# Plain fp32 projections, a new order of the loop over octets, and feed-forward buffers for every tile

### What is the reference?

```python
q = rope((layernorm(x) @ Wq).reshape(b, n, 32, 16), pos)
k, v = split(ctx @ Wkv)                  # k = rope(k, pos)
attn = softmax(q @ k.T / 4) @ v
x = x + tanh(g_xattn) * (attn @ Wout + bout)
h = gelu(silu(bitlinear(layernorm(x), w1, b1)))
h = layernorm(h) * ln_g + ln_b
x = x + tanh(g_ffn) * bitlinear(h, w2, b2)
# bitlinear: rms norm; rows rounded to 8 bits by their largest entry;
# weights rounded to -1, 0, 1 by the mean of their absolute values
```

### What does the change do?

- The matrices stay as they are loaded. A step of a projection is one fp32 matmul with one bank as its target, in place of three fp32r matmuls; all making of high and low parts of weights, rows, context and attention is gone.
- The keys and the values halves of Wkv are loaded separately. There are seven load buffers in place of four, and an eighth raw chunk lies in the place of the second weight matrix, so the loads of the second matrix wait for nothing.
- In the loop, the output projection of tile b - 1 is issued between the octets of tile b, and the steps of the queries of tile b + 2 are interleaved with weighted values and scores. The keys of tile b + 2 come at the end.
- Rounding and ternary weights move to the second and third turn of the loop and beyond it.
- In the feed-forward there are four hidden buffers and four normalised ones, and the hidden product cycles through four banks. ScalarE's order after the loop changes: GELU and variance of tile 0 come before SiLU of tile 1.

```diff
-        Wqh, Wql = sb("Wqh", [P, KD, D], F32R), sb("Wql", [P, KD, D], F32R)
-        Wkvh, Wkvl = sb("Wkvh", [P, KC, 2 * D], F32R), sb("Wkvl", [P, KC, 2 * D], F32R)
-        Woh, Wol = sb("Woh", [P, KD, D], F32R), sb("Wol", [P, KD, D], F32R)
+        Wq_sb, Wkv_sb, Wo_sb = sb("Wq_sb", [P, KD, D]), sb("Wkv_sb", [P, KC, 2 * D]), sb("Wo_sb", [P, KD, D])
...
-        stage = [sb(f"stage{n}", [P, CW]) for n in range(NW)]
...
+        stage = [sb(f"stage{n}", [P, CW]) for n in range(2 * NW - 1)]
...
-        hid = [m[:, :, :].rearrange("p c n -> p (c n)") for m in (rope_mem, halves_mem)]
+        hid = [m[:, :] for m in stage[1:5]]
         zqT = zqT_mem[:, :].bitcast(BF16).rearrange("p (c n) -> p c n", n=P)
-        z = stage[0:2]
+        z = [m[:, :, :].rearrange("p c n -> p (c n)") for m in (rope_mem, halves_mem, pv_mem)] + [stage[0][:, :]]
...
+        bQ, bH = [bR[3], bR[0], bS[0], bS[1]], [bR[2], bR[1], bR[3], bR[0]]
...
-                def split_terms(dst, hT, lT, Wh, Wl, cols, signal, lo_ready):
-
-                    chunks = len(hT)
-                    terms = [(s, w, c) for s, w in ((hT, Wh), (lT, Wh), (hT, Wl)) for c in range(chunks)]
-                    for n, (s, w, c) in enumerate(terms):
-                        if n == 2 * chunks:
-                            for ready in lo_ready:
-                                pe.wait_ge(ready, 1)
-                        ins = pe.matmul(dst, s[c], w[:, c, cols], start=(n == 0), stop=(n == len(terms) - 1))
-                        if n == len(terms) - 1:
+                def product(dst, lhsT, W, cols, signal):
+
+                    chunks = len(lhsT)
+                    for c in range(chunks):
+                        ins = pe.matmul(dst, lhsT[c], W[:, c, cols], start=(c == 0), stop=(c == chunks - 1))
+                        if c == chunks - 1:
                             ins.then_inc(signal, 1)
                         yield
...
-                def queries_keys(t):
...
+                def queries(t):
+                    pe.wait_ge(s_mat[0], 16)
+                    pe.wait_ge(s_xT, t + 1)
+                    if t == 2:
+                        pe.wait_ge(s_vs, 1)
+                    if t == 3:
+                        pe.wait_ge(s_rope, 5)
...
-                    yield from split_terms(q_bank[t][:, :], [xTh[:, c, :] for c in range(KD)],
-                                           [xTl[:, c, :] for c in range(KD)], Wqh, Wql, slice(0, D), s_q,
-                                           (s_split[0], s_split[4]))
-                    pe.wait_ge(s_hi, 2)
-                    pe.wait_ge(s_cTh, 1)
...
+                    yield from product(k_bank[t][:, :], [cT[:, t, c, :] for c in range(KC)], Wkv_sb, slice(0, D), s_k)
...
+                def out_projection(t):
+                    pe.wait_ge(s_mat[2], 16)
+                    pe.wait_ge(s_aT, t + 1)
+                    yield from product(bO[1][:, :], [aT[:, c, :] for c in range(KD)], Wo_sb, slice(0, D), s_o)
...
-                        at_least(pe, s_silu, NF * t + n - 1)
-                        dst = bR[0] if n % 2 == 0 else bR[3]
-                        pe.matmul(dst[:, :], r3T[32 * n:32 * n + 3, t % 2, :], b1s[32 * n:32 * n + 3, :], start=True,
+                        at_least(pe, s_silu, piece - len(bH) + 1)
...
-                for b in range(NT):
+                for b in range(NT - 1):
                     r, n = b + 1, b + 2
-                    on_r, on_n = r < NT, n < NT
+                    on_n = n < NT
+                    values_next = values(r)
+                    outp = out_projection(b - 1) if b else iter(())
+                    queries_next = queries(n) if on_n else iter(())
                     shifted(b, 0)
-                    if on_r:
-                        some(values(r), 99)
-                        stack_chunk(r, 0)
-                        stack_chunk(r, 1)
+                    if b:
+                        total(b - 1)
+                        attention_transposed(b - 1)
+                    some(values_next, 1)
                     shifted(b, 1)
-                    if on_r:
-                        stack_chunk(r, 2)
-                        stack_chunk(r, 3)
-                    weighted_values(b, 0)
-                    shifted(b, 2)
-                    if on_r:
-                        score(r, 0)
-                    weighted_values(b, 1)
-                    if b in (0, 2):
-                        total(b // 2)
-                    shifted(b, 3)
-                    if on_r:
-                        score(r, 1)
-                    tokens_back(b, 0)
+                    some(values_next, 99)
+                    some(outp, 2)
                     if on_n:
                         rows_transposed(n)
+                    shifted(b, 2)
+                    some(outp, 99)
+                    stack_chunk(r, 0)
+                    stack_chunk(r, 1)
+                    weighted_values(b, 0)
+                    some(queries_next, 1)
+                    shifted(b, 3)
+                    stack_chunk(r, 2)
+                    stack_chunk(r, 3)
+                    weighted_values(b, 1)
+                    some(queries_next, 1)
+                    tokens_back(b, 0)
+                    score(r, 0)
                     weighted_values(b, 2)
-                    if on_r:
-                        score(r, 2)
+                    some(queries_next, 1)
+                    score(r, 1)
                     weighted_values(b, 3)
-                    if on_r:
-                        score(r, 3)
+                    if b == 2:
+                        quantised_row(0)
+                    score(r, 2)
+                    some(queries_next, 99)
+                    score(r, 3)
                     tokens_back(b, 1)
-                    qk = queries_keys(n) if on_n else iter(())
-                    outp = out_projection(b)
-                    some(qk, 12)
-                    if b == NT - 1:
-                        some(hidden(0), NF)
-                    some(outp, 1)
-                    if on_r:
-                        maxima_transposed(r)
-                    some(qk, 99)
-                    some(outp, 99)
-                    if b in (1, 2):
-                        quantised_row(b - 1)
-
+                    maxima_transposed(r)
+                    if on_n:
+                        some(keys(n), 99)
...
-                some(hidden(1), NF)
+                some(hidden(1), 99)
+                some(hidden(2), 99)
                 quantised_row(3)
-                some(hidden(2), NF)
-                some(hidden(3), NF)
                 hidden_rows(0, 0)
                 hidden_rows(0, 1)
-                for t in range(NT):
-                    if t != 1:
-                        later = 1 if t == 0 else t
-                        hidden_rows(later, 0)
-                        hidden_rows(later, 1)
+                some(hidden(3), 99)
+                ffn_out(0, 0)
+                ffn_out(0, 1)
...
+                exponential(last, 0)
+                attention_out(last - 1)
+                exponential(last, 1)
+                exponential(last, 2)
+                exponential(last, 3)
+                values_out(last, 0)
                 values_out(last, 1)
                 silu(0, 0)
                 silu(0, 1)
-                attention_high(last)
+                attention_out(last)
+                ternary(6)
                 silu(0, 2)
                 silu(0, 3)
+                gelu(0)
+                variance(0)
+                ternary(7)
                 silu_row(1)
-                gelu(0)
+                squares(0)
                 gelu(1)
-                variance(0)
                 variance(1)
                 silu_row(2)
-                squares_row(0)
-                squares_row(1)
+                integers_out(0)
                 silu_row(3)
                 gelu(2)
-                integers_out(0)
+                variance(2)
+                squares(1)
                 gelu(3)
-                variance(2)
+                variance(3)
                 integers_out(1)
-                squares_row(2)
-                variance(3)
+                squares(2)
                 integers_out(2)
-                squares_row(3)
+                squares(3)
```

More of the change, by code:

```diff
@@ L137, in build @@
         rden, attn = sb("rden", [P, HEADS]), sb("attn", [P, D])
+        ang, turn, red, redc = (attn[:, NT * NANG * n:NT * NANG * (n + 1)].rearrange("p (t a) -> p t a", t=NT)
+                                for n in range(4))
         table_probe = sb("table_probe", [P, 1])
@@ L248, in _ @@
                 sp.dma_start(rows[:, 0, :], x[0, :, :]).then_inc(s_x[0], 16)
[L249 to L252, removed]
+                sp.dma_start(Wq_sb[:, :, :], Wq).then_inc(s_mat[0], 16)
+                sp.dma_start(cT[:, :, :, :], ctxT).then_inc(s_ctx, 16)
+                sp.dma_start(Wkv_sb[:, :, 0:D], Wkv[:, :, 0:D]).then_inc(s_mat[1], 16)
```

(230 more changed lines are left out.)

394 lines of the change are left out of this document (172 added, 222 removed).

### Where does the old version spend its time?

The page is one execution under the profiler, slowest core; times in us unless marked ns, Lnnn a source line. Parts: engine busy times, 40 slices in busy tenths (PEclk is TensorE's granted clock), DMA queues, the critical chain, the costliest instruction groups (busy, mean ns, idle before and its releaser), DMA issues.

```text
span 243.7 us, 3287 instructions; the slowest of 8 cores (233.2 to 243.7 us)
## 1 busy us (share of the span) xinstructions
PE 159.6 (65%) x1227; PEld 98.4 (40%) x1227; DVE 137.5 (56%) x254; ACT 123.6 (51%) x138; POOL 96.8 (40%) x121
## 2 busy tenths in 40 slices
PE   0186556908849974779583584897908957583864
PEld 0154344607637663557452453525303213331431
DVE  6697958562273642796348534201539943559761
ACT  2650468137553597007947038422399294927510
POOL 3253659419470760028648118000408234013330
PEclk9996775865985999589798577559985597589599
DMA  5979992000008106300000004400000000001011
GB/s 115 296 244 347 214 246 97 0 0 3 0 0 285 65 3 219 125 0 3 3 0 0 4 0 172 175 0 0 0 0 0 3 1 0 0 15 71 0 43 46
DMA packets 3927, 17.01 MB, mean 70 GB/s; under 512 B 828, under 2 KB 828, under 8 KB 2248
## 3 DMA queue, kind: packets, MB, share of 16 engines
q1 hardware_dynamic: 3912, 16.81, 22.1%
HBM read 15.76 MB, written 1.05 MB: 69 GB/s over the span
## 4 chain that ended last, share of the span: by engine, by line
PE 42%; DVE 27%; ACT 13%; issue 10%; POOL 4%; DMA 1%; POOLq 1%; ACTq 0%; SPq 0%; DVEq 0%
PE bank L288 11%; PE bank L471 8%; DVE neg_max L1004 7%; PE bank L349 4%; PE bank L496 4%; PE bank L468 3%; PE bank L401 3%; ACT pv_mem L638 3%; PE bank L362 3%; POOL rope_mem L811 2%; DVE stage L1105 2%; DVE xTl L973 2%; PE bank L382 2%; ACT xn_mem L678 1%; DVE wsum L960 1%
## 5 line engine op out<-in xcount | busy, mean ns | idle before, releaser
L638 ACT ACTIVATE pv_mem<-bank,e_scale 128x1024 f32<-128x1024 f32 x16 | 17.8, 1112 | 13.7 <-PE bank L386 13.7
L471 PE MATMUL bank<-w1T,xqT 128*128 128x512 bf16 x64 | 23.1, 500 | 0.0
L1004 DVE TENSOR_REDUCE neg_max<-bank 128x8 f32<-128x1024 f32 x16 | 19.5, 1221 | 6.2 <-PE bank L362 6.1
L496 PE MATMUL bank<-w2T,zqT_mem 128*128 128x512 bf16 x64 | 17.9, 440 | 2.7 <-ACT zqT_mem L684 2.1
L349 PE MATMUL bank<-identh,halves_mem 128*128 128x128 f16 x128 | 12.1, 270 | 11.2 <-ACT halves_mem L616 6.7
L795 POOL TENSOR_SCALAR stage<-stage,sw 128x2048 f32<-128x2048 f32 x8 | 15.6, 1971 | 8.6 <-DVE sw L969 8.6
L811 POOL TENSOR_TENSOR rope_mem<-rope_mem 128x512 f32<-128x512 f32 x8 | 10.2, 1280 | 19.5 <-DVE rope_mem L992 19.4
L362 PE MATMUL bank<-KT,QT 64*128 64x128 f16 x128 | 6.9, 234 | 14.0 <-DVE neg_max L1004 13.1
L349 PEld LDWEIGHTS bank<-identh,halves_mem 128*128 128x128 f16 x128 | 10.4, 123 | 13.5 <-ACT halves_mem L616 10.8
L382 PE MATMUL bank<-QT,KT 64*128 64x128 f16 x128 | 9.9, 232 | 8.4 <-ACT pv_mem L638 8.4
L973 DVE TENSOR_TENSOR xTl<-bank,xTh 128x512 fp32r<-128x512 f32 x8 | 5.5, 687 | 17.3 <-ACT xTh L649 8.7
(11 more groups left out here) (196 smaller groups left out, 432.2 us busy)
## 6 DMA issues: line engine op xcount, KB each, us to landing
stage<-in_w1T SPq DMA_DIRECT2D x4, 1024.0 KB, 24.0
stage<-in_w2T SPq DMA_DIRECT2D x4, 1024.0 KB, 6.0
rows<-in_x SPq DMA_DIRECT2D x4, 256.0 KB, 12.8
rope_mem<-in_Wq SPq DMA_DIRECT2D x1, 1024.0 KB, 7.4
halves_mem<-in_Wkv SPq DMA_DIRECT2D x1, 1024.0 KB, 12.4
pv_mem<-in_Wout SPq DMA_DIRECT2D x1, 1024.0 KB, 17.5
stage<-in_ln_g SPq DMA_DIRECT2D x1, 1024.0 KB, 4.8
stage<-in_ln_b SPq DMA_DIRECT2D x1, 1024.0 KB, 5.8
```

What stands on the lines that cost most here:

```text
L471: ins = pe.matmul(dst[:, :], xqT[:, t % 2, kc, :], w1T[:, kc, 512 * n:512 * n + 512], start=False, stop=(kc == KD - 1))
L496: ins = pe.matmul(bS[t % 2][:, :], zqT[:, m, :], w2T[:, m, :], start=(m == 0), stop=(m == KF - 1))
L638: act.activation(probs[j % 2], shifted_octet, ACT.Exp, scale=e_scale[:, t:t + 1]).then_inc(s_exp, 1)
L1004: dve.tensor_reduce(neg_max[:, 8 * j:8 * j + 8], score_octet.rearrange("p i (a n) -> p (i a) n", n=P), AX_X, ALU.max, negate=True).then_in ...
```

### How fast was the old version?

| what | value |
| --- | --- |
| time, median of three runs | 245.61 us (243.93 to 246.96) |
| profiled execution | 245.79 us, span of its slowest core 243.7 us |
| TensorE matmuls busy | 159.6 us (65% of the span) |
| TensorE weight loads busy | 98.4 us (40%) |
| VectorE busy | 137.5 us (56%) |
| ScalarE busy | 123.6 us (51%) |
| GpSimd busy | 96.8 us (40%) |
| chain that ended last | TensorE 42%, VectorE 27%, ScalarE 13%, issue 10% |
| mean granted TensorE clock, eight cores | 0.797 to 0.824 |

### What was predicted before the run?

No engine was taken as full; a chain hopping between TensorE, VectorE and ScalarE set the time. The sum was 245.6 - 4.5 - 9 - 10 + 2.5 = 224.6 us; predicted 224 us, range 209 to 243.

### Faster or slower?

Change in run time: -6.7%.

The kernel after takes 230.05 us (median of four, 229.21 to 230.64) against 245.7 us before, a ratio of 0.9335 with a 95% interval of 0.927 to 0.940. That ratio is taken over the fast runs alone; the two medians as they stand give 0.936. The profiled execution took 230.64 us, its span 228.9 us. First the page of after: busy times, then matmuls and granted TensorE clock in 40 equal slices (tenths of the time busy, tenths of the full clock), then the shares of the chain that ended last.

What follows compares the result with a forecast made beforehand.

Steps and rivals of the forecast that it cites:

- TensorE's own work: Projections on TensorE: plain fp32 in place of split matmuls should hardly change its work; set to zero over 48 steps.
- The prediction's prices of a step: Projection step on TensorE: three split matmuls 1.36 to 1.99 us; plain fp32 1.41 us, estimated as four 353 ns transposes.
- The way in which the time could have ended higher: Projections: plain fp32 at 1.9 us a step against 1.4 over 48 steps, only the start's gain left: 265 us; slower 0.11.
- The start: Start: splits of Wq and of the context, 2.35 and 2.10 us, leave VectorE's part of the chain; 4.5 us gone.
- The loop: Tile loop: queries and output projection go between octets, two subtractions a tile drop; 3 us at each of three boundaries, 9 us.
- The feed-forward: After the last SiLU, 35.7 us to the end: a buffer for each tile works earlier tiles off sooner; 10 us gone.
- two more table switches: Feed-forward on ScalarE: more switches between SiLU and GELU give back some 2.5 us.

### Why was the prediction right in its direction and size, and wrong in its places?

The forecast was 224 us, 21.6 us less; measured are 230.05 us, 15.7 us less. **The main cause of the measured gain is the plain arithmetic: with the projections in plain fp32 and everything else in the old order, the kernel took 232.6 us, 13.9 us less than the kernel before beside it (246.4 us). The new order, more buffers and banks together add only some 2.5 us to that (232.6 to 230.05 us).** The 2.5 us is a difference between runs made at different times, over which the kernel before itself moved by 0.8 us (medians of 245.7, 246.4 and 246.5 us). The new order with the splits kept was not run, so what it is worth there is not shown.

About half of the 13.9 us came by the end of the loop: on the slowest cores, which the profiles show, the last exponential started 6.4 us sooner. Here the low parts of rows and attention on VectorE are the one share that was isolated: without those eight subtractions, and with all matmuls of the splits kept (the low terms of the rows are then left out of the result), the old kernel started its last exponential 9.5 us sooner and took 238.7 us, 7.8 us less.

The other half came behind the loop, with a higher granted clock of TensorE (1.00 is always the higher of its two levels, 2.4 GHz, and 0.50 always the lower, 1.2 GHz). From the last exponential to the end of the last sum of attention and rows, the eight cores of the kernel before differ, with the same program. First its slowest core, then core 1 (us, then busy time of TensorE's matmuls and weight loads, VectorE, ScalarE and GpSimd, granted clock, DMA share, GB/s):

```profile
152.20:171.20 19.00, 16.78 (x83) 8.50 (x84) 2.68 (x8) 6.09 (x8) 0.00 (x0) 0.70 0.14 56
```

```profile
148.80:164.40 15.60, 13.38 (x83) 7.64 (x84) 2.69 (x8) 6.11 (x8) 0.00 (x0) 0.90 0.15 47
```

Six cores took 19.0 to 20.5 us there at a clock of 0.65 to 0.70; cores 1 and 7 took 15.6 us at 0.90, for as many matmuls, and ended at 233 us where the others ended at 239 to 244 us. With plain fp32 in the old order all eight took 15.4 to 15.5 us at 0.90 to 0.92. At that clock the split kernel is as fast there as the plain one, so the 3.6 us that the slowest core gained in this stretch, and the 5 us on most others, go with the clock. Another 2.8 us came in the hidden products, from the last sum to the last SiLU, on the slowest core alone: it took 34.4 us at 0.75 before, its neighbours 31.6 to 31.8 us at 0.79 to 0.80, as all eight did with plain fp32. Why plain fp32 brought the higher clock was not tested.

- TensorE's own work was taken as unchanged, but rose a little: the projections kept it busy for 50.2 us before and 55.3 us after, though the mean clock was higher after. The prediction's prices of a step, 1.36 to 1.99 us split and 1.41 us plain, were added from mean record times, which overlap and mix clocks. At full clock eight records took 3.43 us, so one step of two records took 0.86 us, against 3 x 0.25 = 0.76 us for a step of three (twelve fp32r matmuls in 3.03 us). The way in which the time could have ended higher, 1.9 us for a plain fp32 step, did not come.
- The start was to give 4.5 us, from two splits on VectorE. The first rotation came 5.0 us sooner, the right size; but with the splits alone removed it came only 2.6 us sooner, so the rest came with the rest of the change.
- The loop was to give 9 us because queries and output projection would fill waits for exponentials. This step failed. From the first to the last exponential the kernel took 97.1 us before and 94.8 us after, and 91.4 us with plain fp32 in the old order. The projections did not vanish from the path, they moved along it: the four exponentials of tile 1 spread from 10.0 us (first to last start, 84.2 to 94.1) to 16.5 us (67.2 to 83.7), while the gap from there to tile 2 shrank from 22.6 to 13.4 us.
- Not in the sum at all was the stretch from the first rotation to the first exponential, 9.1 us shorter (30.3 to 21.1 us). In the new loop it counts: with the parts of the bias b1 put back ahead of the first exponential the kernel took 238.8 us, 8.7 us more. In the old loop it counted for less: taking the copy of b1 out of the way there brought the first exponential 7.1 us forward and the time only to 243.05 us.
- The feed-forward was to give 10 us for its buffers, less 2.5 us for two more table switches. This step failed in its sign. The switches came as counted (six SiLU and GELU table loads of 1.28 us in place of four), and the earlier tiles were worked off sooner, as forecast: the first result came at 184.5 us instead of 217.5. But the last one gained nothing by it: from the last SiLU to the last result the kernel took 35.6 us before and 44.7 us after, 9 us lost where 7.5 were to be won. One cause is shown: VectorE was programmed to take tile 2 only behind the factors of tile 1, whose squares ScalarE ran at 187.8 us, though VectorE's work for them was done at 177.5 us. Running these squares between the last SiLUs brought tile 2 on VectorE 5.4 us forward and the time to 227.1 us. With that the stretch still took 41.2 us; what the other 5.5 us of the loss come from stays open.

Added up over the milestones, the slowest core gained 5.0 us at the start, 9.1 ahead of the first exponential, 2.3 in the loop, 4.2 from there to the last sum of attention and rows and 3.2 from there to the last SiLU, and lost 9.0 at the end. Only the first of these came as forecast. The misses went in opposite ways, so that the sum held better than its terms was luck. The new order was worth 11.1 us over plain fp32 in the old one until the last SiLU (192.1 to 181.0 us), and 8.5 us of that were given back by the end (36.1 us from there to the last result against 44.7 us).

Taking the hidden product of tile 3 ahead of the transposes of tile 0, with VectorE and ScalarE to match, gave nothing (231.8 us): TensorE then waited 6.03 us for ScalarE, whose program had GELU and variance of tile 1 ahead of the SiLUs that free the banks. What the splits of the weights and of the context are worth by themselves remains open.

### What carries over to other kernels?

A split into high and low parts that costs TensorE no more than plain fp32 still costs the other engines, and above all their hand-overs: price the subtraction that stands between a transpose and its product by the wait that it makes, and not by its busy time (here 5.5 us busy, 7.8 us of the time). Before a gain is put down to waits that fell away, compare the granted clock of the same stretch on all cores. Extra buffers give only what the engines' program orders let them use; before counting on them, look on each engine for the instruction that stands in front of the next tile's and see what it waits for. And where work is moved off a gap into a loop, check whether the loop stretches by as much.

### What was not expected of the hardware?

A plain fp32 step of 128 x 512 costs little more than three fp32r matmuls: 0.86 against 0.76 us at full clock, and 3.5 times a bf16 matmul of the same shape (0.97 us for four). The Trainium skill, "FP8 and Floating Point Precision", section "TensorE Precision Notes", says that true FP32 takes four passes through the array; the 3.5 times here are near to that.

The granted clock differs between stretches with nearly the same matmuls. From the last exponential to the last sum of attention and rows it was on the slowest core 0.70 before, 0.92 with plain fp32 in the old order, 0.53 without the low parts of rows and attention, and 1.00 after, that is, between nearly always at the lower level (1.2 GHz) and always at the higher one (2.4 GHz). In the stretch at 0.53, TensorE was busy for 20.8 of the 22.3 us, so a busy engine did not have the higher clock there. It differs even between cores that run one program: 0.65 to 0.70 on six and 0.90 on two of the kernel before, 19.0 to 20.5 us against 15.6 us. What set it was not tested.
